# Summing gathered table rows on TensorE instead of GpSimd, in a 64-pair software-pipelined kernel

**Trace summary.** The page is one execution under the profiler, slowest core; times in us unless marked ns, Lnnn a source line. Parts: engine busy times, 40 slices in busy tenths (PEclk is TensorE's granted clock), DMA queues, the critical chain, the costliest instruction groups (busy, mean ns, idle before and its releaser), DMA issues.

```text
span 13657.7 us, 333164 instructions
## 1 busy us (share of the span) xinstructions
PE 12106.0 (89%) x83744; PEld 9087.6 (67%) x83744; DVE 10901.5 (80%) x37633; ACT 10280.9 (75%) x24787; POOL 6716.5 (49%) x5160
## 2 busy tenths in 40 slices
PE   6898988989889889898898998988989889889898
PEld 4666666666666666666666666666666666666666
DVE  7887888778888788787887887878878888788785
ACT  5777777777777777777777777777777777777776
POOL 4454554544545445454455454554544545445453
PEclk9999999999999999999999999999999999999998
DMA  2222222222222222222222222222222222222222
GB/s 71 84 81 79 85 80 83 83 79 85 80 81 85 79 83 82 81 86 80 83 83 81 85 82 79 86 81 84 81 80 87 80 81 85 79 84 82 79 86 64
DMA packets 612336, 1112.80 MB, mean 81 GB/s; under 512 B 134096, under 2 KB 150992, under 8 KB 610384
## 3 DMA queue, kind: packets, MB, share of 16 engines
q1 hardware_dynamic: 461648, 816.40, 19.3%
q0 software_dynamic: 131072, 268.70, 7.5%
q10 hardware_dynamic: 17696, 4.46, 0.1%
HBM read 1084.90 MB, written 4.19 MB: 80 GB/s over the span
## 4 chain that ended last, share of the span: by engine, by line
PE 53%; DVE 17%; ACT 14%; issue 8%; DVEq 7%; ACTq 0%; POOL 0%; DMA 0%; POOLq 0%
PE p_d L1440 22%; PE p_s L1428 6%; ACT ew L1173 6%; PE p_g L1391 5%; PE p_s L1429 5%; DVE ew L944 5%; ACT gath L1216 2%; PE p_f L1375 2%; DVEq L686 2%; PE p_x L1582 2%; PE p_x L1519 2%; ACT prob L1246 1%; PE p_x L1575 1%; DVEq L914 1%; PE p_x L1505 1%
## 5 line engine op out<-in xcount | busy, mean ns | idle before, releaser
L1173 ACT ACTIVATE ew<-p_s 128x512 f32<-128x512 f32 x12288 | 7098.5, 619 | 2165.8 <-PE p_s L1429 1950.1
L1440 PE MATMUL p_d<-ew,tab 128*128 128x256 f32 x24576 | 7741.1, 398 | 423.9 <-ACT dense_t_sb L1178 222.8
L643 POOL DMA_INDIRECT gath<-in_table,idx x4096 | 5113.9, 1249 | 5640.8 <-PE p_s L1429 5076.2
L944 DVE SCALAR_TENSOR_TENSOR ew<-ew 128x1024 f32<-128x1024 f32 x3072 | 4007.7, 1308 | 1850.0 <-ACT ew L1173 1757.2
L1440 PEld LDWEIGHTS p_d<-ew,tab 128*128 128x128 f32 x24576 | 3817.4, 196 | 863.4 <-issue 672.7
L1428 PE MATMUL p_s<-mov,rank_sel 128*128 128x256 f16 x12288 | 3419.9, 278 | 587.5 <-ACT ew L1173 524.2
L1429 PE MATMUL p_s<-mov,piece_sel 128*128 128x256 f16 x12288 | 3417.9, 278 | 0.0
L1428 PEld LDWEIGHTS p_s<-mov,rank_sel 128*128 128x128 f16 x12288 | 1239.6, 101 | 1360.4 <-issue 1026.8
L1429 PEld LDWEIGHTS p_s<-mov,piece_sel 128*128 128x128 f16 x12288 | 1223.3, 100 | 1262.4 <-issue 113.3
L657 POOL TENSOR_TENSOR gath<-gath 128x1024 f32<-128x1024 f32 (+2 forms) x768 | 1372.3, 1787 | 1158.8 <-PE p_s L1429 1063.9
L1216 ACT ACTIVATE gath<-gath,kv_w 128x128 f32<-128x128 f32 x4096 | 1457.4, 420 | 2.4 <-DMA gath<-in_table,idx 2.4
(11 more groups left out here) (234 smaller groups left out, 12097.5 us busy)
## 6 DMA issues: line engine op xcount, KB each, us to landing
tab<-in_dense_t SPq DMA_DIRECT2D x3072, 256.0 KB
gath<-in_table,idx POOLq DMA_INDIRECT x4096
xin<-in_x SPq DMA_DIRECT2D x64, 128.0 KB, 2.6
out<-h_out ACTq DMA_DIRECT2D x64, 64.0 KB, 1.7
row_consts<-in_rows SPq DMA_DIRECT2D x1, 548.0 KB, 4.3
w_sb<-in_w SPq DMA_DIRECT2D x1, 512.0 KB, 6.1
w_sb<-in_w ACTq DMA_DIRECT2D x1, 256.0 KB, 4.6
gath<-in_wqpk_t SPq DMA_DIRECT2D x1, 256.0 KB, 5.6
```

The costliest lines, as they stand in the source:

```text
L643: G.indirect_dma_start(out=gath[:, slot, k, :], out_offset=None, in_=table[:, :], in_offset=bass.IndirectOffsetOnAxis(ap=idx[pair.par][:, ...
L944: V.scalar_tensor_tensor(four[:, :, 2 * T:4 * T], four[:, :, 0:2 * T], CHOSEN, four[:, :, 2 * T:4 * T], ALU.is_gt, ALU.mult).then_inc(dens ...
L1173: A.activation(ew[:, c % EW_RING, :], p_s[c % PS_RING][:, :], ACT.Exp).then_inc(dense_e_ready, 1)
L1440: last = M(p_d[:, 0:2 * T], tab[:, u % TAB_RING, i, :], ew[:, c % EW_RING, 2 * T:4 * T], start=(k == 0), stop=(k == CHUNKS - 1))
```

**Starting point.**

| | before |
|---|---|
| time of the profiled execution | 13659.51 us |
| its span | 13657.7 us |
| granted TensorE clock, mean | 0.957 |
| TensorE matmul busy | 12106.0 us (89%) |
| VectorE busy | 10901.5 us (80%) |
| ScalarE busy | 10280.9 us (75%) |
| GpSimd busy | 6716.5 us (49%) |
| chain that ended last | PE 53%, DVE 17%, ACT 14%, issue 8%, DVEq 7% |
| GpSimd adds, 128x1024 (of 4 sizes) | x256, mean 2358 ns |
| ScalarE copies to rank_key, 128x192 | x256, mean 348 ns |
| ScalarE scaled copies to l1_x (named prob_t), 128x128 | x512, mean 451 ns |

**Reference program.**

```python
# per token and head: 16 best of 64 x 64 product keys, from two lists of 16 best
scores, idx = jax.lax.top_k(sim, 16)                      # two sides
final_scores, pk_idx = jax.lax.top_k(score, 16)           # of 256 candidates
final_scores = softmax(final_scores)
k = jnp.einsum('bnhk,bnhkd->bnhd', final_scores, keys_table[ind])    # tables of 8 x 4096 rows
v = jnp.einsum('bnhk,bnhkd->bnhd', final_scores, values_table[ind])
...                                                       # causal attention with these k, v
out = jnp.einsum('bhjd,bhde->bhje', v1, softmax(k1, axis=-2).T @ q1)  # the second attention, cut
...
for e in range(8):                                        # experts, weighted by the best two
    y = y + (gelu(xn @ W1[e] + b1[e]) @ W2[e] + b2[e]) * w_full[..., e, None]
```

**Change tried.** The halving adds on GpSimd go away. For each gathered head j (two entries at a time, 256 columns) TensorE multiplies the 16 scaled rows by the identity and accumulates them in a PSUM bank, `p_g`, in four parts of four matmuls; ScalarE copies the bank to `kv`. The bank is the one that the rank maps and the dense heads' transposes use in turn. Gathers and scalings get new beats, counted back from the sums. The copies to `rank_key` and the product `l1_x` move from ScalarE to VectorE (the latter as one operation for eight), `l1_v_t` is copied two steps later, the experts' sum on VectorE is cut by two more yields, the loop of the engines holds four pairs instead of two, and some beats of the front and of the tail's end move by one or two. GpSimd's own loop stays at two pairs.

```diff
-TAIL_END = LAG + 5
+TAIL_END = LAG + 6
-FRONT = spread(at_unit(3, 0) + 2, BEATS - 4,
+FRONT = spread(at_unit(3, 0) + 2, BEATS - 2,
...
+def at_sum(j, part):
+    return CHUNKS * ((j + 1) * DENSE // GATHERED - 1) + 22 + part
+WEIGH = min(0.95 * BEATS / (2 * GATHERED), (at_sum(0, 0) - 4) / 2) / (3 - RING // 2)
...
 def at_weigh(m, part):
-    return at_gather(m + 1, 0) + 5 + 0.72 * TOPK * GATHER_STEP * part / 4
+    return at_sum(m // 2, 0) - 2 - WEIGH * (2 - m % 2 - part / 4)
 def at_gather(m, k):
-    return GATHER_AT + GATHER_STEP * (TOPK * m + k)
+    return at_weigh(m, 0) - WEIGH * (1 - k / TOPK) - 6
...
-    with eng.Fori(0, (PAIRS - 4) // 2) as it:
-        for q in range(2):
-            period(Pair(2 * it + q + 1, it + q, 1 - q), Pair(2 * it + q, it, q), Pair(2 * it + q + 2, it + 1, q),
-                   Pair(2 * it + q + 3, it + q + 1, 1 - q))
+    with eng.Fori(0, (PAIRS - 4) // 4) as it:
+        for q in range(4):
+            period(*(Pair(4 * it + q + k, 2 * it + (q + k) // 2, (q + k) % 2) for k in (1, 0, 2, 3)))
...
-            for i, half in enumerate((8, 4, 2)):
-                if i > 0:
-                    hold(pool, halved, 3 * head + i)
-                G.tensor_tensor(gath[:, slot, 0:half, :], gath[:, slot, 0:half, :], gath[:, slot, half:2 * half, :],
-                                ALU.add).then_inc(halved, 1)
-            hold(pool, halved, 3 * head + 3)
-            G.tensor_tensor(kv[pair.par][:, p, :, h, :], gath[:, slot, 0, :].rearrange("t (s c) -> t s c", s=2),
-                            gath[:, slot, 1, :].rearrange("t (s c) -> t s c", s=2), ALU.add).then_inc(summed, 1)
...
+            for p in range(2):
+                for s in range(SIDES):
+                    V.tensor_copy(rank_key[:, DENSE * p:DENSE * p + DENSE, :, s, :],
+                                  top_i[:, s, HEADS * p + GATHERED:HEADS * p + HEADS, :, None]
+                                  .to_broadcast([T, DENSE, TOPK, 2]))
...
+            yield BACK["l1_x"]
+            dve.wait_ge(l1_o_mm, count)
+            shape = [128, L1_HEADS, L1_HEADS, T // L1_HEADS]
+            V.tensor_tensor(l1_x, px[:, 0, 0:128].rearrange("d (m j) -> d j m", j=L1_HEADS)[:, :, None, :]
+                            .to_broadcast(shape),
+                            head_of[:, None, :, None].to_broadcast(shape), ALU.mult).then_inc(l1_x_ready, 1)
...
+            yield BACK["out"] + 1.5
             V.tensor_tensor(y_e, y_e, w_full[:, :, :, None].to_broadcast([T, 2, E, C]), ALU.mult)
             V_sync()
+            yield BACK["out"] + 3
             V.tensor_reduce(y_sum[:, :, :], y_e.rearrange("t p e c -> t p c e"), AX.X, ALU.add)
...
+        def keep(pair, j):
+            act.wait_ge(summed, GATHERED * pair.n + j + 1)
...
+                last = A.copy(kv[pair.par][:, p, :, h:h + 2, :].rearrange("t s h c -> t h s c"),
+                              p_g[:, 0:256].rearrange("t (h s c) -> t h s c", h=2, s=2))
...
+                for part in range(4):
+                    yield at_sum(k, part)
+                    if part == 0:
+                        hold(pe, bank_free, bank_use(pair, "sum", k))
+                        hold(pe, scaled, 2 * GATHERED * pair.n + 2 * k + 2)
+                    slot = 2 * ((GATHERED * pair.par + k) % 2)
+                    for t in range(4 * part, 4 * part + 4):
+                        last = M(p_g[:, 0:2 * KV], ident[:, :], gath[:, slot:slot + 2, t, :],
+                                 start=(t == 0), stop=(t == TOPK - 1))
+                last.then_inc(summed, 1)
```

More of the change, by code:

```diff
@@ L107, in at_unit @@
     return at_select(UNIT_US * u + us)
-FRONT = spread(at_unit(3, 0) + 2, BEATS - 4,
-               "xin_tr:3 x2t:3 conv:8 stats:6 mean:6 dev:20 var:16 root1:4 h0:8 root2:3 xh1:3 gram:2 gram_copy:2 "
-               "attn_m:2 attn_m_copy:2 attn0:2 h1:4 root3:3 xh2:3 xh2_tr")
+FRONT = spread(at_unit(3, 0) + 2, BEATS - 2,
+               "xin_tr:3 x2t:3 conv:8 stats:6 mean:6 dev:20 var:16 root1:4 h0:8 root2:3 xh1:4 gram:2 gram_copy:2 "
+               "attn_m:2 attn_m_copy:2 attn0:2 h1:4 root3:3 xh2:4 xh2_tr")
 def at_prep(d, beat):
@@ L137 @@
               "gap:5 gap_e:3 mix:6 hid:9 y:3 out:7 store")
-SUMS_AT = SELECT_END + 0.5
-GATHER_AT = SUMS_AT + 7 - BEATS
-GATHER_STEP = (BEATS - 28) / (2 * GATHERED * TOPK)
+def at_sum(j, part):
+    return CHUNKS * ((j + 1) * DENSE // GATHERED - 1) + 22 + part
+WEIGH = min(0.95 * BEATS / (2 * GATHERED), (at_sum(0, 0) - 4) / 2) / (3 - RING // 2)
 def mov_slot(d):
@@ L150, in at_weigh @@
 def at_weigh(m, part):
-    return at_gather(m + 1, 0) + 5 + 0.72 * TOPK * GATHER_STEP * part / 4
+    return at_sum(m // 2, 0) - 2 - WEIGH * (2 - m % 2 - part / 4)
 def at_gather(m, k):
-    return GATHER_AT + GATHER_STEP * (TOPK * m + k)
-def at_add(m):
-    return SUMS_AT + 7.5 * m
+    return at_weigh(m, 0) - WEIGH * (1 - k / TOPK) - 6
 def after_dense(d):
@@ L168, in after_dense @@
     return ready + 0.7, ready + 3.25
-BANK_ORDER = [k for _, k in sorted([(after_dense(d)[1] % BEATS, ("dense", d)) for d in range(DENSE)]
+BANK_ORDER = [k for _, k in sorted([(at_sum(j, 0), ("sum", j)) for j in range(GATHERED)]
+                                   + [(after_dense(d)[1] % BEATS, ("dense", d)) for d in range(DENSE)]
                                    + [(at_fill(d, i), ("map", 3 * d + i))
@@ L451, in build @@
     scaled = sem("scaled")
-    halved = sem("halved")
     summed = sem("summed")
@@ L456, in build @@
     ranks_ready = sem("ranks_ready")
-    keys_ready = sem("keys_ready")
     map_tr = sem("map_tr")
@@ L491, in build @@
     l1_a_ready = sem("l1_a_ready")
+    values_ready = sem("values_ready")
     l1_o_mm = sem("l1_o_mm")
@@ L629, in gather @@
                 if h == 0:
-                    yield at_gather(m, 0) - 0.2
                     hold(pool, idx_ready, 2 * pair.n + p + 1)
-                if positive(2 * GATHERED * pair.n + m - RING + 1):
-                    yield at_gather(m, 0) - 0.1
-                    hold(pool, summed, 2 * GATHERED * pair.n + m - RING + 1)
+                if m % 2 == 0 and positive(GATHERED * pair.n + m // 2 - 1):
+                    hold(pool, summed, GATHERED * pair.n + m // 2 - 1)
                 slot = (2 * GATHERED * pair.par + m) % RING
                 for k in range(TOPK):
-                    yield at_gather(m, k)
                     at = TOPK * h + k
@@ L646, in gather @@
                     ).then_inc(gathered[pair.par][m], 16)
[L648 to L653, removed]
-            for i, half in enumerate((8, 4, 2)):
-                if i > 0:
-                    hold(pool, halved, 3 * head + i)
-                G.tensor_tensor(gath[:, slot, 0:half, :], gath[:, slot, 0:half, :], gath[:, slot, half:2 * half, :],
-                                ALU.add).then_inc(halved, 1)
-            hold(pool, halved, 3 * head + 3)
-            G.tensor_tensor(kv[pair.par][:, p, :, h, :], gath[:, slot, 0, :].rearrange("t (s c) -> t s c", s=2),
-                            gath[:, slot, 1, :].rearrange("t (s c) -> t s c", s=2), ALU.add).then_inc(summed, 1)
[L663 to L670, removed]
+        gather(Pair(0, 0, 0))
         with pool.Fori(0, PAIRS // 2 - 1) as it:
             for q in range(2):
[L673 to L677, removed]
+                gather(Pair(2 * it + q + 1, it + q, 1 - q))
+        gather(Pair(PAIRS - 1, (PAIRS - 1) // 2, 1))
     @block.vector
@@ L913, in select @@
                                 rank_inv[:, None, :, None].to_broadcast([T, 2 * DENSE, TOPK, 2]), ALU.mult)
+            for p in range(2):
[3 more added lines that the diff above has]
+                                  .to_broadcast([T, DENSE, TOPK, 2]))
             V_sync()
-            dve.wait_ge(keys_ready, count)
             yield from prepare(pair, 0)
@@ L1147, in select @@
             A.copy(h1[pair.par][:, :, :], h1_new[:, :, :]).then_inc(h1_kept, 1)
[L1149 to L1157, removed]
             yield from prepare(pair, 0)
@@ L1221, in sums @@
             for kind, k in BANK_ORDER:
-                if kind == "dense" and k < DENSE - 1:
+                if kind == "sum":
+                    yield at_sum(k, 5)
+                    keep(pair, k)
+                elif kind == "dense" and k < DENSE - 1:
                     yield after_dense(k)[1] + 1.15
                     keep_dense(pair, k)
+        def keep(pair, j):
+            act.wait_ge(summed, GATHERED * pair.n + j + 1)
+            first, second = divmod(2 * j, GATHERED), divmod(2 * j + 1, GATHERED)
+            if first[0] == second[0]:
+                p, h = first
+                last = A.copy(kv[pair.par][:, p, :, h:h + 2, :].rearrange("t s h c -> t h s c"),
+                              p_g[:, 0:256].rearrange("t (h s c) -> t h s c", h=2, s=2))
+            else:
+                for i, (p, h) in enumerate((first, second)):
+                    last = A.copy(kv[pair.par][:, p, :, h, :],
```

(12 more changed lines are left out.)

**Forecast.** TensorE was taken as full in a period's first half, with VectorE busy in its second-half holes (chain 53% and 17%). Per pair 6.3 - 4 - 0.7 - 3 = -1.4 us, -90 us in all: 13560 us, range 13330 to 13820.

**After the run.** The edit cost 1.4% of the run time.

The changed kernel took 13854.36 us in the median (13850.93 to 13869.04, six runs), the kernel before 13665.9 us beside it: a ratio of 1.0140 with a 95% interval of 1.0127 to 1.0153. The change made the kernel slower by 191 us (1.4% of 13666), 3.0 us for each of the 64 pairs.

A forecast was written before the change was run, and what follows sets the result against it.

The forecast's parts named there:

- The price of the sums on TensorE: 32 added float32 matmuls of 256 columns a pair, 0.43 us each: 13.8 us of a 213 us period if none hidden.
- The step that failed: Hiding of both sums in TensorE's holes: 4 us of the first, about 3.5 of the second, leaving 6.3 us added.
- gains put at 7.7 us: Three gains a pair set against the sums: 4 us GpSimd's adds, 0.7 us loop boundary, some 3 us other moves.
- The first sum: Beats 86 to 89, 6.9 us, right before a 3.7 us hole where VectorE is busy: 4 us expected hidden.
- the second sum: Beats 182 to 185, where TensorE was read as idle 4.5 of 8.5 us: about 3.5 of 6.9 us hidden.
- GpSimd's adds: Their end relieves VectorE's rank maps (1371 ns mean, 1.14 us undisturbed) and masks: 4 us a pair on the path.
- The loop: Loop boundary costs TensorE 3.1 us; 15 boundaries less give 47 us, 0.7 us a pair.
- The other moves: Fewer ScalarE operations, split experts' sum, fewer holes ahead of low clock: some 3 us more a pair.
- The path named for a slower end: Sums push back chunks in a second half that cannot catch up; 10 of 13.8 us stay, 13800 us; slower: 0.37.

**Why the prediction was wrong.**

The main cause of the slower kernel is that most of the sums' time on TensorE was added to the period, the time that the pipeline takes for one pair of sequences. Each pair puts 13.8 us of float32 matmuls into stretches where TensorE is full. With three quarters of these matmuls left out the changed kernel fell from 1.0140 to 0.9752 of the kernel before, 530 us; with all of them kept but cut to a quarter of their columns, to 0.9795. The other parts, run without the sums, made it faster: 195 us for the GpSimd adds left out, 220 us for the moved operations and the longer loop.

- The price of the sums on TensorE, 0.43 us a matmul and 13.8 us a pair, was right: four of them take 1.73 us in the trace after.
- The step that failed: 7.5 of the 13.8 us were to be hidden in holes and 6.3 us left. The run with three quarters of the matmuls left out shows 8.3 us paid of 10.4, and the last quarter adds up to 3.4, so 8.3 to 11.7 us of 13.8 were paid. The measured loss of 3.0 us a pair and the gains measured apart (3.4 and 3.0 us) add up to 9.4 us if the parts simply add; they need not, as some moved operations ran beside GpSimd adds that the changed kernel does not have. By that sum, 3.1 of the 4.4 us between the forecast (1.4 us a pair faster) and the result (3.0 us slower) are this step, and 1.3 us are gains put at 7.7 us that measured 6.4 us.
- Why less was hidden. A beat is one of the 192 table chunks of a pair. The first sum (beats 86 to 89) was put ahead of a hole of 3.7 us that VectorE's work ended, and I took the hole to be filled by what comes before it. But VectorE and ScalarE wait for TensorE's beats in program order. While TensorE adds up, they run dry (ScalarE was busy for 2.76 of 9.50 us), and VectorE's work comes later; the hole moves along and shrank from 3.66 to 2.70 us only. With the first sum ten beats later, beside VectorE's own work, the hole closed and the kernel took 13710.4 us, 126 us less. So the place matters, for 2.0 us a pair; that VectorE's own work is the reason is read from the windows. For the second sum I read a window of the wrong beats: idle time of TensorE in beats 187 and on (the window began at 6648.0 us, beat 187 at 6647.0 us), while the sum stands in 182 to 185, where TensorE had no idle time at all (0.00 us in beats 176 to 183). Those beats grew by 5.2 us. The idle time behind them did close, from 3.34 to 0.85 us, but with a quarter of the sums it was 1.09 us as well, so it was not the sum that filled it.
- GpSimd's adds, estimated at 4 us on the path: leaving three of the four out gave 195 us, 3.0 us a pair. The mechanism, operations of VectorE stretched beside them, was right and the size a little high. Part of the estimate took 1.14 us, a piece of the chain of waits, for the length of a rank map undisturbed; without the adds it took 1218 ns in the mean, so a map lost 0.15 us and not 0.23.
- The loop, 47 us for 15 crossings of its end less: alone it gave 60 us (37 to 82). Right.
- The other moves (less work on ScalarE, the experts' sum split, fewer holes ahead of a low clock), estimated at 3 us: with the loop they gave 220 us, so 2.5 us a pair without it. The size was near, but the prediction missed a wait that went with the work: ScalarE stood for 4.7 us a pair ahead of its copies of the rank keys, which take 1.1 us, and TensorE's idle time in those beats fell from 5.34 to 1.31 us when they went to VectorE. How much of the 2.5 us this wait is was not run alone.
- The path named for a slower end, sums that push back the chunks behind them so that 10 of 13.8 us stay, with 13800 us, is close to what happened. With three quarters of the matmuls left out, 3.5 of the 5.2 us taken from the first sum came off and 4.6 of the 5.2 us from the second, so the second half did not make up for its sum, and the first made up for a third of its own. What was wrong was to hold this path for the less likely one.

What stays open: how the new beats of gathers and scalings share in the result. They were never run alone. The run with a quarter of the sums has them in and is 2.5% faster than before, so by themselves they do not explain the loss, but they may cost a little: beats 48 to 63 took 12.36 us before, 13.58 us with all of the change but the sums and these beats, and 14.87 us with them.

**What to carry to other kernels.**

A hole on an engine is not by itself room for work that is put ahead of it. If the other engines follow that engine beat by beat, they can be starved while the new work runs, and the hole comes later. Here more was hidden where the engine that ends the hole had work of its own to do meanwhile, so look at that engine's busy time beside the insertion and at the beats, not only at the nearest idle window. Before moving work to the engine with the largest share of the chain, price it in full and ask for gains of that size elsewhere: here the parts that took nothing from TensorE (moved copies, split sum, longer loop) gave 1.6% by themselves. And an operation on an in-order engine costs what it waits as well as what it runs, so the engine that makes its input can be the better place for it.

**What the runs showed of the hardware.**

- A float32 matmul of 128x128 with the identity runs as two recorded passes. With 256 columns it holds TensorE for 0.43 us, with 64 columns for 0.21 us: a quarter of the columns saved half of the time only.
- VectorE beside GpSimd's adds: two operations of 128x64 took 2.67 us in place of 0.79, and a mask 1308 ns in the mean over the program in place of 1223 ns without the halving adds. A VectorE addition of 128x128 that a move put beside them went from 323 to 2239 ns in the mean.
- TensorE's mean granted clock rose with its load, from 0.957 before to 0.975 after and 0.983 with the first sum ten beats later, as idle time fell from 22.5 to 15.2 and 14.0 us a period. In the window with the hole the clock was 0.80 (after) and 0.89 (before). How much time the higher mean clock gives back was not measured by itself.
